# Transposed score items spread 3, 2, 3, 0 over a unit's steps, and contexts turned two units after their scores

**Profile.** The page is one execution under the profiler, slowest core; times in us unless marked ns, Lnnn a source line. Parts: engine busy times, 40 slices in busy tenths (PEclk is TensorE's granted clock), DMA queues, the critical chain, the costliest instruction groups (busy, mean ns, idle before and its releaser), DMA issues.

```text
span 277.0 us, 4502 instructions; the slowest of 8 cores (274.4 to 277.0 us)
## 1 busy us (share of the span) xinstructions
PE 238.3 (86%) x1732; PEld 141.0 (51%) x1732; DVE 192.8 (70%) x421; ACT 128.2 (46%) x257; POOL 42.1 (15%) x118
## 2 busy tenths in 40 slices
PE   7779999999988999995989976786864799799994
PEld 2338666766644546351555544445432555455653
DVE  5496677677420466489999999999999940352745
ACT  2404566566561060526666957775533226114014
POOL 4100004000000203001333342432200000010130
PEclk9986999999995999997555979997997559999999
DMA  6800000000000000000000000000000000000000
GB/s 138 251 1 2 0 2 1 2 4 0 2 0 0 2 0 0 2 0 1 0 1 2 1 0 2 0 2 0 4 0 0 0 2 1 0 2 0 1 0 21
DMA packets 1638, 3.13 MB, mean 11 GB/s; under 512 B 336, under 2 KB 1232, under 8 KB 1616
## 3 DMA queue, kind: packets, MB, share of 16 engines
q1 hardware_dynamic: 1616, 2.83, 4.0%
HBM read 2.70 MB, written 0.13 MB: 10 GB/s over the span
## 4 chain that ended last, share of the span: by engine, by line
PE 52%; DVE 38%; ACT 3%; issue 3%; POOL 1%; DMA 1%; DVEq 0%
DVE mpad L813 12%; PE low L490 11%; PE sbank L466 9%; DVE W L839 9%; PE pv L524 8%; DVE top L841 8%; PE low L434 3%; PE sbank L434 3%; PE low L639 3%; PE low L441 2%; PE sbank L597 2%; PE low L561 1%; PE pv L510 1%; PE sbank L627 1%; PE low L446 1%
## 5 line engine op out<-in xcount | busy, mean ns | idle before, releaser
L665 ACT ACTIVATE pT<-low 128x512 f32<-128x512 f32 x128 | 70.1, 593 | 59.3 <-PE low L490 58.5
L490 PE MATMUL low<-qp,kx 32*128 32x256 f32 x512 | 95.1, 458 | 0.5 <-ACT pT L665 0.5
L466 PE MATMUL sbank<-kx,qm 32*128 32x512 f32 x256 | 82.2, 741 | 14.5 <-DVE mpad L813 13.5
L813 DVE TENSOR_REDUCE mpad<-sbank 128x2 f32<-128x1024 f32 x64 | 77.4, 1218 | 18.7 <-PE sbank L466 18.5
L490 PEld LDWEIGHTS low<-qp,kx 32*128 32x128 f32 x512 | 63.3, 214 | 9.5 <-ACT pT L665 3.0
L466 PEld LDWEIGHTS sbank<-kx,qm 32*128 32x128 f32 x256 | 24.3, 209 | 37.8 <-DVE mpad L813 23.4
L524 PE MATMUL pv<-pT,vp 128*32 128x256 f32 x512 | 38.0, 423 | 1.2 <-DVE ctxt L790 1.2
L714 ACT ACTIVATE junk<-E,cand 128x512 bf16<-128x512 f32 x31 | 22.3, 721 | 11.7 <-POOL cand L382 6.1
L434 PE MATMUL sbank<-warm 128*128 128x512 bf16 x100 | 25.1, 403 | 1.4 <-POOL warm L346 1.4
L524 PEld LDWEIGHTS pv<-pT,vp 128*32 128x32 f32 x512 | 14.5, 116 | 19.3 <-issue 12.6
L839 DVE MATCH_REPLACE8 W<-top,W 128x512 f32<-128x512 f32 x36 | 24.2, 676 | 0.0
(11 more groups left out here) (188 smaller groups left out, 251.0 us busy)
## 6 DMA issues: line engine op xcount, KB each, us to landing
w_B<-in_B SPq DMA_DIRECT2D x1, 896.0 KB, 10.4
row_pack<-in_rows SPq DMA_DIRECT2D x1, 704.0 KB, 8.1
w_A<-in_A SPq DMA_DIRECT2D x1, 576.0 KB, 9.6
x<-in_x SPq DMA_DIRECT2D x1, 256.0 KB, 2.9
w_first<-in_first SPq DMA_DIRECT2D x1, 206.0 KB, 2.9
out<-x_out SPq DMA_DIRECT2D x2, 64.0 KB, 1.7
colp<-in_colp SPq DMA_DIRECT2D x1, 0.5 KB, 10.7
own_at<-in_own_at SPq DMA_DIRECT2D x1, 1.0 KB, 11.1
```

The source lines that it names most:

```text
L466: last = pe.matmul(sbank[n % 2][:, c, :], qm[g][lines, tokens], kx[K_OF[g]][lines, :], start=True, stop=True)
L490: last = pe.matmul(low[:, item % ST_BANKS, kt % 2 * HALF:(kt % 2 + 1) * HALF], kx[K_OF[g]][lines, kt * P:(kt + 1) * P], qp[u % 2][lines, : ...
L665: act.activation(pT[u % 2][:, j, 2 * a:2 * a + 2, :], low[:, n % ST_BANKS, :].rearrange("p (k q) -> p k q", q=HALF), ACT.Exp, scale=SCALE) ...
L813: dve.tensor_reduce(lines[:, p % 2 * 2:p % 2 * 2 + 2, ONES_AT[g]], sbank[step % 2][:, :, :], AX.X, ALU.max, negate=True).then_inc(sem("max ...
```

**Old kernel.**

- time, median of 3 runs: 278.97 us (277.99 to 279.76)
- profiled execution: 278.69 us, span 277.0 us
- spans of the eight cores: 274.4 to 277.0 us
- TensorE matmul busy: 238.3 us, 86%
- VectorE busy: 192.8 us, 70%
- ScalarE busy: 128.2 us, 46%
- chain that ended last: TensorE 52%, VectorE 38%, ScalarE 3%
- exponentials, L665: 128, 593 ns each, 70.1 us
- transposed score matmuls, L490: 512, 95.1 us busy
- score matmuls, L466: 256, 82.2 us busy, 14.5 us idle before, 13.5 of it on the maximum
- maximum, L813: 64, 1218 ns each, 18.7 us idle before, 18.5 of it on the scores

**Reference program.**

```python
x = x + _L0_attn_a_ref(_layernorm(x), ...)      # round A
x = x + _L0_ffn_ref(_layernorm(x), ...)
x = x + _L0_attn_b_ref(_layernorm(x), ...)      # round B: dense and sparse
x = x + _L0_ffn_ref(_layernorm(x), ...)
# dense attention in both rounds:
attn_logits = jnp.einsum('bqhd,bkhd->bhqk', Q, K) * scale
attn_weights = jax.nn.softmax(attn_logits, axis=-1)
out_heads = jnp.einsum('bhqk,bkhd->bqhd', attn_weights, V)
# round B beside it: top-k of a second softmax
topv, topi = jax.lax.top_k(aw, kk)
```

**Patch.** The items of a unit, eight as before, are issued three, two, three and none in its four steps instead of two in each. Of a step's items the first is issued ahead of the values of that step and the others behind them; the turn comes last. The first item of a round is issued in step 5 instead of step 6. A context is turned two units after its scores instead of three, so a round has ten turns instead of eleven. Row groups, banks and waits of one item are as they were.

```diff
--- before.py
+++ after.py
@@ -48,10 +48,11 @@
 KT_PAIRS = T // 2
 ITEMS = 2 * PAIRS
 ST_BANKS = 3
-LAG = 6
+ITEM_LAG = 12
+ITEMS_BESIDE = (3, 2, 3, 0)
 PV_STEPS = (10, 11)
 TURN_STEP = 4
-CONTEXT_UNITS = 3
+CONTEXT_UNITS = 2
 TURNS = UNITS + CONTEXT_UNITS
 TINY = -2.0 ** -126
 EPS = 1e-5
@@ -275,6 +276,10 @@
         VALUES_AT = {first + PER_UNIT * u: (u, a) for a, first in enumerate(PV_STEPS) for u in range(UNITS)}
         TURN_AT = {TURN_STEP + PER_UNIT * v if v < UNITS else
                    PV_STEPS[-1] + 2 + PER_UNIT * (v - CONTEXT_UNITS): v for v in range(TURNS)}
+        ITEMS_AT = {}
+        for step in range(max(TURN_AT)):
+            first = step // PER_UNIT * 2 * PER_UNIT + sum(ITEMS_BESIDE[:step % PER_UNIT]) - ITEM_LAG
+            ITEMS_AT[step] = [n for n in range(first, first + ITEMS_BESIDE[step % PER_UNIT]) if 0 <= n < ITEMS]
         SIDES = {"A": {0: [("project_v", "A"), ("setup", "A")]}, "B": sparse_sides()}
         LAST = {k: max(max(TURN_AT), max(SIDES[k])) + 1 for k in "AB"}
 
@@ -467,30 +472,29 @@
                                      start=True, stop=True)
                 last.then_inc(sem("s_done"), 1)
 
-            def st_pair(r, n):
-
-                u, p = divmod(n, PER_UNIT)
+            def st_item(r, item):
+
+                u, m = divmod(item, 2 * PER_UNIT)
+                p, c = divmod(m, 2)
                 g = u % G
-                a, first = p // 2, (1 - p % 2) * 2
-                if p == 0:
+                a, j = p // 2, (1 - p % 2) * 2 + c
+                if m == 0:
                     pe.wait_ge(sem("q_max"), UNITS * r + u + 1)
-                if n == 0:
+                if item == 0:
                     pe.wait_ge(sem("q_high"), 2 * (r + 1))
                     pe.wait_ge(sem("k_in"), 2 * (r + 1))
                     if r:
                         pe.wait_ge(sem("sp_exp"), T)
-                for c in range(2):
-                    item = 2 * n + c
-                    if item == 2:
-                        take("misc", ("exp_done", ITEMS * (r + 1)))
-                    elif item >= ST_BANKS:
-                        pe.wait_ge(sem("exp_done"), ITEMS * r + item - ST_BANKS + 1)
-                    lines = slice((first + c) * VW, (first + c + 1) * VW)
-                    for kt in (2 * a, 2 * a + 1):
-                        last = pe.matmul(low[:, item % ST_BANKS, kt % 2 * HALF:(kt % 2 + 1) * HALF],
-                                         kx[K_OF[g]][lines, kt * P:(kt + 1) * P], qp[u % 2][lines, :],
-                                         start=True, stop=True)
-                    last.then_inc(sem("st_done"), 1)
+                if item == 2:
+                    take("misc", ("exp_done", ITEMS * (r + 1)))
+                elif item >= ST_BANKS:
+                    pe.wait_ge(sem("exp_done"), ITEMS * r + item - ST_BANKS + 1)
+                lines = slice(j * VW, (j + 1) * VW)
+                for kt in (2 * a, 2 * a + 1):
+                    last = pe.matmul(low[:, item % ST_BANKS, kt % 2 * HALF:(kt % 2 + 1) * HALF],
+                                     kx[K_OF[g]][lines, kt * P:(kt + 1) * P], qp[u % 2][lines, :],
+                                     start=True, stop=True)
+                last.then_inc(sem("st_done"), 1)
 
             def turns(r, v):
 
@@ -528,12 +532,15 @@
             def core(r, step):
                 if step < PAIRS:
                     s_pair(r, step)
-                if 0 <= step - LAG < PAIRS:
-                    st_pair(r, step - LAG)
+                items = ITEMS_AT.get(step, ())
+                for item in items[:1]:
+                    st_item(r, item)
+                if step in VALUES_AT:
+                    values(r, *VALUES_AT[step])
+                for item in items[1:]:
+                    st_item(r, item)
                 if step in TURN_AT:
                     turns(r, TURN_AT[step])
-                if step in VALUES_AT:
-                    values(r, *VALUES_AT[step])
 
             def piece(name, k):
                 if name == "turn":
@@ -674,9 +681,8 @@
                                    accum_out=sall[:, i:i + 1]).then_inc(sem("sp_exp"), 1)
 
             def core(r, step):
-                if 0 <= step - LAG < PAIRS:
-                    exp_item(r, 2 * (step - LAG))
-                    exp_item(r, 2 * (step - LAG) + 1)
+                for item in ITEMS_AT.get(step, ()):
+                    exp_item(r, item)
                 u, a = VALUES_AT.get(step, (0, 0))
                 if a:
                     act.wait_ge(sem("pv_done"), 2 * (UNITS * r + u + 1))
```

**Predicted.** TensorE was taken to bound round A, with VectorE busy 98.45 of 105 us in round B. About +1 us over seven units, less about 0.6 in round A's tail, net about +0.3: 279.2 us, range 276.2 to 282.4.

**Effect.** The edit cost 2.0% of the run time.

The kernel after takes 285.1 us (median of 5 runs) against 278.97 us before; the ratio is 1.0195, with a 95% interval of 1.0163 to 1.0228. The forecast was 279.2 us with a range up to 282.4: it was too low.

What follows compares the result with a forecast made beforehand.

Steps and rivals of the forecast that it cites:

- In round B VectorE is busy nearly all the time and keeps its order, so what TensorE gains or loses is hidden: Round B: VectorE busy 98.45 of 105 us, TensorE waiting 12.2 us for it, so TensorE's changes there add nothing.
- One context turn less: End of each round: one context turn fewer returns about 0.6 us in round A.
- Trade in a unit of round A: Round A, each four-step unit: 0.85 to 1.07 us added, 0.79 removed, so 0.1 to 0.3 us slower.
- the lone item: First step of a unit: the third item needs a row group the score pair holds and runs alone, about 0.85 us.
- the wait for the bank: Round A, between turn and next values: the last item waits for one of three banks; removing this saves 0.79 us.
- The clock stays: Whole kernel: the clock was to stay as before, adding no time.
- No exponential stands ahead of the copy: Contexts turned earlier need their copy at once, but no exponential was to stand ahead of it; no size given.
- The way to the other side: Lone item hidden beside other matmuls: 0.79 us times eight units and shorter tail give 272.0 us; over 1% faster, chance 0.2.
- Late copies that hold the turn in both rounds: Slow-side risk in both rounds: late copies could hold the turn; no size given; over 1% slower, chance 0.21.

**Why the prediction was wrong.**

The forecast was 279.2 us, no change; the kernel takes 285.1 instead of 278.97 us (ratio 1.0195). The main cause is round B. There the items placed behind the values reorder ScalarE's work, so that the turn of the maxima (the transposes on TensorE that VectorE and all later scores wait for) comes late; and in the drained end of the round, where no scores are left, the odd items break pairs. With the spread in round A alone the kernel took 278.97 us, ratio 0.9987. From the end of round A to round B's last maximum (the score stretch) the kernel before needs 123.0 us on every core, the kernel after 125.9 to 127.9; from there to the dense result (the tail) 25 us before and 28.4 after. On the slowest core these are 4.9 and 3.0 us more; with 2.5 us less in round A they make the 5.3 us between the two profiled spans.

Point by point:

- **"In round B VectorE is busy nearly all the time and keeps its order, so what TensorE gains or loses is hidden": wrong, and this step failed.** VectorE was busy 98.45 of 105 us, and TensorE waited 12.2 us for it; I took both as slack. But the third engine, ScalarE, holds TensorE's turn, and its program has tests that wait for GpSimd between the exponentials. The spread takes away the exponentials that stood between these tests and the context's copy. Turns then waited 4.0 to 4.6 us for the copy, none before, and behind them VectorE waited for scores. With the items in pairs on TensorE, and only a third step's tests held back on ScalarE until right before the copy, the score stretch was 127.3 to 132.0 us and the kernel took 289.1 us; the same pairs without that had 123.4. With three items ahead of the turn but none behind the values it was 123.4 us. With the exponentials of the late items moved back behind the tests, under the spread, the copy was never awaited, yet the stretch was still 125.2 to 127.6 us, as the second and third items ahead of the turn waited for those exponentials. That both ways lead through ScalarE is shown; their exact shares are not.
- **One context turn less was counted as a gain in each tail: in round B the tail grew.** Where no scores are left, a lone item takes as long as a pair (2.07 and 2.08 us at half clock), and the spread leaves lone ones, on either side of a unit's border, where the second waits for the next unit's queries. With pairs again once the scores are done, the tail fell from 28.4 to 26.5 us on most cores and the kernel took 282.76 us. In round A the forecast gain of 0.6 us came out: at full clock the end of the round took 17.9 us instead of 18.6. But with pairs everywhere and the earlier turn it took 18.6, so the turn alone does not give it.
- **Trade in a unit of round A, 0.85 to 1.07 us added against 0.79 removed: right in kind, the size of both off a little.** 0.83 added, 0.90 removed, 7.62 us a unit for 7.69. That the lone item, which runs between the scores and the turn, would be the price was right, and it is paid for: with two, three, three and no items a step, which takes it away, the wait for the bank came back, 7.69 us.
- **"The clock stays": wrong, but it is not the cause.** TensorE's clock was 0.70 instead of 0.77 of full speed in the same 105 us. From round B's first to its last maximum the kernel after took 99.1 to 101.0 us at 0.75 to 0.77. With three items ahead of the turn and none behind the values one core had 0.78 there and took 96.6 us, as the others did. With pairs and the tests held back a core with 0.83 took 100.5 us. What stays open is how much a stretch at half clock enlarges each late turn: in the kernel after, VectorE's waits stand in or just behind such stretches, and in a kernel that turns contexts three units later again two cores with the same 0.77 had score stretches of 126.1 and 131.7 us.
- **"No exponential stands ahead of the copy": true, and beside the point.** A test did. Turning contexts three units after their scores again, with the spread kept, did not help (289.5 us); the turn needs the newest copy whichever context it turns, as both use one bank.
- **The way to the other side** that I called the strongest was a faster kernel, 272.0 us, by a lone item that would be hidden. Late copies that hold the turn in both rounds, which is how round B went, stood there in half a sentence and without a price; in round A turns waited for a copy no longer than before (0.6 us at its end).

**What to carry to other kernels.**

A reordering on one engine is a reordering on every engine that walks the same schedule. Before counting an engine's gain or loss as hidden, follow each wait of the bound engine's producers back one step further: here VectorE waits for TensorE, which waits for ScalarE, which runs other work whose waits (1.21 us for GpSimd) the edit moved ahead of the one copy that counts. A pattern tuned to the steady state needs its own check where the partners have run out: a lone item takes as long as a pair.

**What the runs showed of the hardware that was not expected.**

- TensorE's clock can stay at half while it is busy most of the time. In round B before, matmuls were in flight for 8.27 of the 10 us from 118.4 to 128.4 us, at full clock; then the clock fell, and from 128.4 to 152.3 us it was 0.50 with matmuls in flight for 20.94 of 23.9 us. The Trainium skill, in TensorE: Matmul & The Clock Gate, section "What's actually happening", names two states of the clock, 1.2 and 2.4 GHz. The trace agrees: every recorded stretch has 0.5 or 1.0.
- The clock makes cores differ that run the same program. With three, one, two and two items a step, round A ended at 87.7 us on one core, which held full clock from 60 to 100 us, and at 93.8 us on another, which had 0.91 and then 0.83. As the time is that of the slowest of eight cores, such a scatter costs by itself: the cores of that execution took 274.2 to 280.6 us.
- An item alone on one row group takes as long as a pair on two: 2.07 and 2.08 us at half clock, 1.13 and 1.14 at full clock.
